# Gathered rows on GpSimd: a small written tile ahead of each gather in place of waits on layers

**Trace summary.** One profiled execution on the slowest core, in us unless ns is written; L12 is line 12 of the kernel. 1 busy time (PEld: TensorE's weight loads), 2 busy tenths in 40 slices (PEclk: granted clock), 3 DMA queues, 4 the chain that ended last, 5 costly groups with the idle time before them and its releaser, 6 DMA issues.

```text
span 1592.6 us, 23906 instructions
## 1 busy us (share of the span) xinstructions
PE 1485.3 (93%) x8358; PEld 1295.1 (81%) x8358; DVE 1182.4 (74%) x2195; ACT 749.4 (47%) x1341; POOL 1024.5 (64%) x951
## 2 busy tenths in 40 slices
PE   5923799999999999999999999999999999999998
PEld 4712688788888888888888888888888888888887
DVE  6824456587888788788878878878887887888741
ACT  3510223355555545554555455455545545555553
POOL 4166676677777777777777777777777777776000
PEclk9956899999999999999999999999999999999999
DMA  8776445434443443444444344444434434443000
GB/s 209 202 203 208 114 111 141 112 105 131 111 128 109 116 126 105 131 111 118 118 116 128 103 132 110 111 124 116 131 101 131 113 108 123 115 131 85 7 4 10
DMA packets 106069, 187.49 MB, mean 118 GB/s; under 512 B 38357, under 2 KB 70490, under 8 KB 105919
## 3 DMA queue, kind: packets, MB, share of 16 engines
q0 software_dynamic: 44688, 123.13, 28.2%
q1 hardware_dynamic: 60701, 62.29, 13.5%
q10 hardware_dynamic: 560, 0.52, 0.1%
HBM read 172.72 MB, written 14.42 MB: 118 GB/s over the span
## 4 chain that ended last, share of the span: by engine, by line
PE 72%; DVE 13%; issue 7%; ACT 4%; POOL 3%; DMA 2%; SPq 0%; DVEq 0%; ACTq 0%
PE bankH L788 36%; PE bankY L817 17%; PE bankE L748 5%; PE bankE L747 5%; PE bankE L740 3%; ACT msg_hi L969 3%; POOL gath L639 3%; DVE onehot L1352 2%; PE bankB L725 1%; DVE x L1466 1%; DVE stats L1415 1%; DVE x L1413 1%; DVE x L1409 1%; PE bankA L765 1%; PE bankE L667 1%
## 5 line engine op out<-in xcount | busy, mean ns | idle before, releaser
L639 POOL DMA_INDIRECT gath<-table,src_win x900 | 1004.1, 1116 | 395.1 <-issue 224.9
L997 ACT ACTIVATE h<-bankH,bn_shift,bn_scale 128x250 f32<-128x250 f32 x800 | 401.6, 553 | 481.8 <-PE bankH L788 476.9
L788 PE MATMUL bankH<-h,w 128*128 128x250 f32 x1600 | 447.1, 399 | 0.0
L817 PE MATMUL bankY<-wo,h 128*125 128x256 f32 x1600 | 378.2, 380 | 1.1 <-DVE x L1466 1.1
L788 PE MATMUL bankH<-xT,w 128*128 128x250 f32 x1600 | 377.3, 379 | 1.8 <-ACT xT L983 1.4
L817 PEld LDWEIGHTS bankY<-wo,h 128*125 128x125 f32 x1600 | 296.5, 188 | 42.1 <-issue 1.4
L788 PEld LDWEIGHTS bankH<-xT,w 128*128 128x128 f32 x1600 | 296.8, 192 | 33.2 <-ACT xT L983 1.1
L1397 DVE TENSOR_TENSOR msg_lo<-gath,msg_hi 128x2340 fp32r<-128x2340 f32 x88 | 228.4, 2595 | 95.7 <-ACT msg_hi L969 95.7
L788 PEld LDWEIGHTS bankH<-h,w 128*128 128x128 f32 x1600 | 279.0, 199 | 17.5
L1466 DVE SCALAR_TENSOR_TENSOR x<-bankY,gate,x 125x256 f32<-125x256 f32 x400 | 174.0, 476 | 152.3 <-PE bankY L817 152.3
L969 ACT ACTIVATE msg_hi<-gath 128x2340 fp32r<-128x2340 f32 x88 | 189.2, 2150 | 190.4 <-PE bankE L748 190.4
(11 more groups left out here) (189 smaller groups left out, 921.9 us busy)
## 6 DMA issues: line engine op xcount, KB each, us to landing
onehot_t<-dst_low SPq DMA_DIRECT2D x48, 576.0 KB, 5.3
gath<-table,src_win POOLq DMA_INDIRECT x900, 2.8
x_res<-in_x SPq DMA_DIRECT2D x25, 250.0 KB
out<-x SPq DMA_DIRECT2D x25, 250.0 KB
table<-gath SPq DMA_DIRECT2D x25, 227.5 KB
w<-in_L_ffn_W SPq DMA_DIRECT2D x8, 512.0 KB, 10.6
gath<-in_x SPq DMA_DIRECT2D x5, 672.0 KB
wo<-in_L_ffn_Wo SPq DMA_DIRECT2D x4, 512.0 KB, 10.4
```

The source lines that it names most:

```text
L639: pool.indirect_dma_start(gath[:, g.slot(u), t, :], None, table, bass.IndirectOffsetOnAxis(src_win[:, g.win, u, t:t + 1], 0)).then_inc(row ...
L788: mm = pe.matmul(target[:, hc * 2 * NT:(hc + 1) * 2 * NT], weights[:, e * KC + c, hc * P:(hc + 1) * P], operand(c), start=(c == 0), stop=( ...
L817: mm = pe.matmul(bankY[0:NT, u * D:(u + 1) * D], h2[:, e % 2, c, u, :], wo[:, e * KC + c, :], start=(c == 0), stop=(c == KC - 1))
L997: ins = act.activation(target[:, e % 2, hc, :, :].rearrange("p u n -> p (u n)"), source[:, hc * 2 * NT:(hc + 1) * 2 * NT], ACT.Relu, bias= ...
```

**Old kernel.**

| what | value |
|---|---|
| median of three runs | 1595.04 us |
| the profiled execution: time, span | 1594.2 us, 1592.6 us |
| TensorE matmul busy | 1485.3 us, 93% |
| TensorE matmul busy in the stretch 800 to 860 us | 59.76 us of 60 |
| VectorE busy in the same stretch | 49.90 us of 60 |
| GpSimd busy in the same stretch | 44.21 us of 60 |
| the 900 gathers (L639) | 1004.1 us busy, mean 1116 ns |
| idle time of GpSimd ahead of them | 395.1 us, of which 224.9 us issue |
| granted TensorE clock over the span | 0.974 |

**Computes.**

```python
x = x + gnn(layernorm(x), dist, W, w_att_src, w_att_dst, src, dst)
x = x + ffn(layernorm(x))
# gnn
ft = (feat @ W).reshape(n, 4, 64)
e_src, e_dst = sum(ft * w_att_src, -1), sum(ft * w_att_dst, -1)
e = leaky(e_src[src] + e_dst[dst])
ex = exp(e - segment_max(e, dst)[dst])
a = ex / segment_sum(ex, dst)[dst] * dist
out = segment_sum(ft[src] * a, dst)
# ffn, for each of 8 experts
h = relu(bn(x @ W1 + b1)); h = relu(bn(h @ W2 + b2)); y += gate * (h @ Wo + bo)
```

**Change tried.** The lists, the table and `pace` go. From pair 1 on, GpSimd writes a tile `beat` of 128 x 125 integers with `iota` ahead of each gather; nothing reads it. Each such write waits for the one 36 rows before it, on the same engine. The wait for a free slot is made every nine rows, for the chunk, in place of every 18, for the tile.

```diff
--- before.py
+++ after.py
@@ -34,8 +34,6 @@
 NORMS = 4
 SLOTS = 4
 WINS = 4
-FROM = 5
-BEHIND = ((1, 1, 1, 0), (1, 1, 2, 0), (1, 1, 1, 2), (1, 1, 1, 2), (1, 2, 1, 2), (1, 1, 1, 2), (1, 1, 2, 0), (1, 1, 2, 0))
 SEG = 2 * H
 NATIVE = 3
 ROWS_CUT = ((0, 112), (112, NT))
@@ -241,6 +239,7 @@
         gate_parts = sb("gate_parts", [P, 2, 4, EX], F32R)
         h1 = sb("h1", [P, 2, KC, 2, NT])
         h2 = sb("h2", [P, 2, KC, 2, NT])
+        beat = sb("beat", [P, NT], I32)
 
         bankA, bankB, bankC = bank("bankA"), bank("bankB"), bank("bankC")
         wgt = bankC[:, 512 - 2 * TH:512].rearrange("p (t h) -> p t h", h=H)
@@ -272,6 +271,7 @@
         dst_low_in = [sem("dst_low_in0"), sem("dst_low_in1")]
         win_first, low_first = sem("win_first"), sem("low_first")
         low_ready, low_stored = sem("low_ready"), sem("low_stored")
+        rested = sem("rested")
         rows_in = [sem(f"rows_in{i}") for i in range(SLOTS)]
         esrc_kept, rel_ready = sem("esrc_kept"), sem("rel_ready")
         bounds_turned, bounds_kept = sem("bounds_turned"), sem("bounds_kept")
@@ -582,60 +582,25 @@
             for r in range(FT):
                 pool.wait_ge(t_stored[r], 32 * len(range(r, NP, FT)))
 
-            def released(events):
-
-                return [(sem, count) if r == 0 else None for sem, count, rows in events for r in range(rows)]
-
-            second = released((
-                (carry_ready, 1, 2), (logit_ready, 1, 2), (ex_ready, 1, 3), (msg_ready, 1, 2), (msg_ready, 2, 2), (msg_ready, 3, 2),
-                (onehot_ready, 5, 2), (msg_ready, 4, 2), (var_ready, 1, 3), (onehot_ready, 7, 2), (var_ready, 2, 2), (xn_ready, 2, 1),
-                (xT_ready, 1, 3), (rexp_ready, 1, 2), (h1_kept, 2, 2), (h2_kept, 1, 2), (h1_kept, 3, 2)))
-            third = released((
-                (esrc_kept, 2, 2), (carry_ready, 2, 2), (h1_kept, 5, 3), (logit_ready, 2, 2), (h1_kept, 6, 2), (msg_ready, 5, 2),
-                (h2_kept, 5, 1), (msg_ready, 6, 2), (msg_ready, 7, 2), (h1_kept, 7, 1), (msg_ready, 8, 2), (h2_kept, 6, 2),
-                (y_added, 5, 2), (agg_done, 6, 2), (agg_done, 7, 2), (agg_done, 8, 2), (var_ready, 4, 2), (h1_kept, 8, 2),
-                (xT_ready, 2, 1)))
-            fourth = released(tuple(
-                (sem, EX + s + d, rows) for s, counts in enumerate(((2, 1, 1), (2, 2, 1), (2, 1, 1), (2, 2, 1)))
-                for (sem, d), rows in zip(((h1_kept, 1), (h2_kept, 0), (y_added, -1)), counts)) + (
-                (h1_kept, 13, 2), (h2_kept, 12, 2), (y_added, 11, 2), (agg_done, 9, 2), (agg_done, 10, 2),
-                (h1_kept, 14, 2), (h2_kept, 13, 2), (y_added, 12, 2), (agg_done, 11, 2)))
-            early = {0: {}, 1: dict(enumerate(second)), 2: dict(enumerate(third)), 3: dict(enumerate(fourth))}
-            assert len(second) == len(third) == len(fourth) == 2 * TE
-
-            def pace(g, row):
-
-                if g.n in early:
-                    event = early[g.n].get(row)
-                    if event is not None:
-                        pool.wait_ge(*event)
-                    return
-                f, step, kind, r = Pair(g.n - 3), FROM, 0, row
-                while r >= BEHIND[step % EX][kind]:
-                    r -= BEHIND[step % EX][kind]
-                    step, kind = (step, kind + 1) if kind < 3 else (step + 1, 0)
-                f, step = f + step // EX, step % EX
-                if r:
-                    return
-                at = f.n * EX + step
-                if kind == 0:
-                    pool.wait_ge(h1_done, at + 1)
-                elif kind == 1:
-                    pool.wait_ge(h2_done, at)
-                elif kind == 2:
-                    pool.wait_ge(y_done, at - 1)
-                else:
-                    pool.wait_ge(agg_done, (f.n + 1) * CHUNKS + step - 1)
+            def rest(row):
+
+                if row > 2 * TE:
+                    pool.wait_ge(rested, row - 2 * TE)
+                pool.iota(beat[:], [[1, NT]], base=0, channel_multiplier=0).then_inc(rested, 1)
 
             def gather(g):
+
                 window_here(pool, g)
                 for u in range(2):
-                    if 2 <= g.n < 2 + NATIVE:
-                        pool.wait_ge(agg_done, (g.n - 2) * CHUNKS + 2 * u + 2)
-                    elif g.n >= 2 + NATIVE:
-                        pool.wait_ge(lo_ready, (g.n - 2 - NATIVE) * CHUNKS + 2 * u + 2)
                     for t in range(TE):
-                        pace(g, u * TE + t)
+                        if t % TC == 0:
+                            c = 2 * u + t // TC
+                            if 2 <= g.n < 2 + NATIVE:
+                                pool.wait_ge(agg_done, (g.n - 2) * CHUNKS + c + 1)
+                            elif g.n >= 2 + NATIVE:
+                                pool.wait_ge(lo_ready, (g.n - 2 - NATIVE) * CHUNKS + c + 1)
+                        if not g.begins(1):
+                            rest(g.tile(u) * TE + t)
                         pool.indirect_dma_start(gath[:, g.slot(u), t, :], None, table,
                                                 bass.IndirectOffsetOnAxis(src_win[:, g.win, u, t:t + 1], 0)
                                                 ).then_inc(rows_in[g.slot(u)], 16)
```

**Forecast.** GpSimd was to become the bound: 51.0 us a pair plus 36 writes gives 57.8 to 59.3 against TensorE's 56.0; last row near 1520, 44 us late, discounted to about 30. Forecast 1625 us, range 1590 to 1652.

**Outcome.** New time over old: 1.0064, so slower.

The changed kernel takes 1604.87 us (median of 9 runs, 1601.41 to 1612.71) against 1595.22 us for the kernel before (10 runs, 1593.60 to 1596.01). The ratio is 1.0064, 95% interval 1.0049 to 1.0079: slower by 0.64%, some 10 us.

The account below looks back on a forecast made before the run.

Parts of the forecast that it names:

- GpSimd becomes the bound: With 36 writes added, GpSimd needs 57.8 to 59.3 us a pair, more than TensorE's 56.0; slower by over 0.2%: 0.6.
- the price of the write: On GpSimd, each write was taken to add 0.19 to 0.23 us on top of the gather's 0.30 us of issue.
- counter-case: Write runs inside the 0.30 us of issue, row about 1.3 us: 1590 us; faster by over 0.2% had chance 0.2.
- A second term: Stretched gathers beside VectorE's subtractions, included through a mean gather of 1.116 us in GpSimd's 51.0 us a pair.
- The start: Gains little: pair 1's rows begin about 133.8 us, not 142.0, end about 187 as before; pair 3 ends near 291.
- The end: After pair 3, 21 pairs of 58.5 us put the last row near 1520 us; before, it starts at 1469.2.
- The rule that everything behind the last row follows it: Nearly everything behind the last gathered row, 117 us, has to follow when that row comes later.
- The discount from 44 to 30 us: End delay of 1520 - 1476 = 44 us, cut to about 30 for slack and fewer stretched gathers when VectorE waits too.
- Release by chunks "adds room for running ahead, not speed": Freeing slots by chunks was to let GpSimd run further ahead without making it faster; no size given.

**Why the prediction was right in direction and wrong in size.**

The main cause of the measured outcome: with a write ahead of each row GpSimd needs 57.2 us for a pair of tiles, where TensorE's share of a pair is 56.03 us, so GpSimd becomes the bound. With the write taken out and all else of the change kept, the kernel took 1591.37 us in place of 1604.87 us. The whole loss is the write's, and more: 13.5 us, of which the removal of the waits together with the release by chunks gives about 3 us back. Missing waits on layers are not the cause, since the kernel without the write has none of them either.

In what follows, a stretched gather is one that takes longer than 0.95 us, and the lead of a pair is the time from the start of its last gather to ScalarE's first reading of its rows.

- GpSimd becomes the bound: right. The chain that ended last went from 72% TensorE to 78% GpSimd, and ScalarE waits for rows 15 times in place of 3. This was forecast by one comparison, 51.0 us plus 36 writes against 56.0 us a pair.
- Failed step, the price of the write: it was taken to come in full on top of the 0.30 us of issue, 0.19 to 0.23 us a row. Measured, a row went from 1.25 to 1.38 us. The write lasts longer than forecast, about 0.26 us, but 0.14 us of it are won back from the issue time, which shrank from 0.30 to 0.16 us. With a write of one number (0.14 us) a row took 1.27 us; with two full writes, 1.67 us. So 36 writes add about 4.5 us a pair, not 6.8 to 8.3 us. The forecast's row was 1.44 us, that of its counter-case, where the write hides in the issue time, about 1.3 us; the measured one lies between them.
- A second term was too low: 36 x 0.166 = 6.0 us a pair for stretched gathers was a mean over all pairs. Pairs 1 to 3 have hardly any; in the steady part the sum above 0.95 us was 7.0 us a pair before and 7.3 to 8 us in most pairs after. The pair came out at 36 x 1.38 + 7.5 = 57.2 us, not 58.5.
- The direction therefore came out right partly by luck. With the measured price of the write the forecast's own comparison gives 51.0 + 4.5 = 55.5 us, under TensorE's 56.0, and so no loss at all. That GpSimd did pass 56 us is due to the 1.5 us of stretched gathers that the forecast had left out: one error hid the other.
- The start: the forecast had the last row of pair 1 at 187 us and pair 3 ending near 291 us. The last row of pair 1 was at 182.9 us and pair 4 started at 284.6 us, since a row costs 1.38 and not 1.44 us. With it the reading of pair 12 is 2.9 us earlier than before, and the rows of pair 4 have a lead of 16 us to use up. It lasts to pair 12; only from there on does each pair lose, 0.89 us over twelve pairs.
- The end: the last row was put near 1520 us and started at 1484.0 us. Of the difference of 36 us, 6.4 us are the start, 20 pairs of 1.3 us make 26 us, and 3.1 us come from the last pair, which was counted as a whole 58.5 us where its last row starts 55.35 us after its first. The rule that everything behind the last row follows it held: before, the reading of pair 24 starts at 1476.5 us, and the forecast 1476; after, at 1484.2 us, and the span is 8.5 us longer.
- The discount from 44 to 30 us was for slack and for fewer stretched gathers when VectorE waits too. Little of the second was seen: the sum above 0.95 us was 8.1 us a pair in pairs 5 to 12 and 7.6 us in pairs 13 to 24. The discount had no working behind it, and it hid part of the error.
- Release by chunks "adds room for running ahead, not speed": it gave no speed, as with release by tiles the kernel took 1604.72 us. The room was not used, as GpSimd never waited for a slot.

Beside VectorE's subtraction of two SBUF tensors (2.60 us) a gather took up to 3.26 us, 2.10 us in the median of 125; beside the equally long multiplication with a PSUM input (2.55 us) the median of 111 was 0.95 us. The Trainium skill's "GPSIMD Engine Reference", section "Specifications", says that GpSimd's SBUF interfaces are shared with VectorE, and that there is contention with VectorE instructions that have two SBUF inputs or run in a 2-port perf mode. By that rule, this case's trace agrees for the two SBUF inputs. As to why a gather can be touched at all, the Trainium skill's "DMA: Bandwidth & Descriptors", section "SWDGE vs HWDGE vs iDMA", says that the descriptor rings are "SBUF state that GpSimd writes during descriptor generation", which VectorE locks GpSimd out of during its 2-port perf mode. That the same holds beside the subtraction is not shown; no run here shows the rings.

What stays open: single runs of the changed kernel spread over 11 us, those of the kernel before over 2.4 us. One gather more or less that falls into a subtraction is worth some 2 us of GpSimd's time (pair 9 had 10.0 us of stretching and pair 8 had 7.6 us), and with GpSimd as the bound that reaches the end; this would give such a spread, but it is not shown, as there is one trace of each kernel. Open as well is why the stretched gathers cost more in the changed kernel (7.6 to 8.1 us a pair) than before (7.0 us).

**What to carry to other kernels.**

An engine that is off the critical path has a budget, and its unit is the period of the bound: here 56.0 us for 36 rows, of which 36 x 1.25 + 7.0 = 52 us were used in the steady part. Before adding work to it, add the work times its count in a period; 0.12 us on a row of 1.25 us, 4.5 us a pair, was enough to pass the limit. Take the used time from the steady part and not from a mean over the whole run, which put it at 51 us. A paced engine hides how near it is: its waits look like idle time, but a wait early on also takes away the lead that would carry it over later shortages, as the kernel before with the writes added and its waits kept showed: it took 1635 us, and 23 of the 32 us more than in the changed kernel were there by pair 5. And if rows arrive in time, where they fall in the period may not matter at all: bunched against the slots, in the kernel without waits and writes, they cost nothing.

**What the runs showed of the hardware.**

- Between two indirect gathers GpSimd has 0.30 us that the profile puts down to issue. A short instruction of its own fits in part: one of 0.14 us adds 0.02 us or less to the row, one of 0.26 us adds 0.12 us, two with a wait between them add about 0.41 us. After one write of either length, 0.16 us of issue remain, after two 0.15 us.
- The same 128x125 integer write took 0.23 us at the start of the kernel before and, in the changed kernel, a median of 259 ns in the loop, where each waits for the one before it.
- With two writes a row TensorE stands idle for about 9 us a pair (busy 517.89 of 600 us from 800 to 1400 us), and its mean granted clock over the span was 0.92 in place of 0.975. The rows below are stretches of 3 us around one such pause (busy time and instructions of PE, PEld, DVE, ACT, POOL, then clock, DMA share, GB/s). TensorE had no matmul from 1050 to 1056 us, and the granted clock fell to 0.50, its 1.2 GHz level. It was still there from 1059 to 1062 us, with TensorE busy again for all of the 3 us; that stretch held 9 matmuls, and the one from 1065 to 1068 us, at 1.00, held 20.

```profile
1050.00:1053.00 3.00, 0.00 (x0) 0.00 (x0) 0.00 (x0) 0.00 (x0) 2.55 (x6) 0.82 0.34 89
1053.00:1056.00 3.00, 0.00 (x0) 0.00 (x0) 0.74 (x2) 1.08 (x2) 2.54 (x7) 0.50 0.31 83
1059.00:1062.00 3.00, 3.00 (x9) 2.38 (x8) 1.61 (x5) 1.01 (x2) 2.69 (x6) 0.50 0.63 164
1065.00:1068.00 3.00, 3.00 (x20) 2.81 (x20) 2.81 (x7) 0.78 (x2) 2.67 (x6) 1.00 0.25 75
```

- With one write a row, where TensorE idles about 1 us a pair (busy 588.17 of 600 us), its granted clock stayed at 1.00, the 2.4 GHz level, from 800 to 1400 us.
